# Mask analysis moved into the first attention, and the last stage's layer norms moved to other steps

### What is the reference?

```
x = x + tanh(g_xattn[0]) * attention0(layernorm(x), ctx)       # one head, 1601 keys, no mask
x = x + tanh(g_ffn[0])   * moe(layernorm(x))                   # 16 experts, top 2, and a shared expert
x = x + tanh(g_xattn[1]) * attention1(layernorm(x), ctx, mask) # 16 heads of 8; where mask == 0 the logit is -1e9
x = x + tanh(g_ffn[1])   * quantized_ffn(layernorm(x))         # rounded to 16 bits by the maximum of the whole tensor
```

### What does the change do?

build_setup is gone. Its constants and gates are made at the start of build_attend_moe's own streams, and the mask is requested behind the first image's keys, into a buffer (xg) that the experts use later. VectorE compares and reduces the mask after the first maximum (see_mask); TensorE counts the 400 tail keys only, and one flag for each query for the other 1201 keys, after the scores of the third half image (count_mask); VectorE judges it there (judge_mask), and the layer norm's transposes of image 2 wait for it, as they share a PSUM bank.

In build_tail_attention the layer norms of images 0 to 14 leave stage E and are appended to the slots of steps 17 and 18, one image per slot, its four operations spread over five slots; image 15 comes at the end. Their small tiles get one place for each image.

```
@@ -98,91 +98,6 @@
-def build_setup(nc, d, g):
...
@@ -252,6 +167,13 @@
         raw = [m.sb(f"qraw{i}", [P, FC, P]) for i in range(3)]
         bm, bs, bi = (m.sb("q" + n, [P, 3, FC * P // BLK]) for n in ("bm", "bs", "bi"))
 
+        early = xg[:].rearrange("p n c -> p (n c)")
+        mask_q = early[:, 0:TT * KEYS].bitcast(I32).rearrange("p (t k) -> p t k", t=TT)
+        seen = early[:, TT * KEYS:2 * TT * KEYS].bitcast(BF16)[:, 0:TT * KEYS].rearrange("p (t k) -> p t k", t=TT)
+        seen_any, seen_head = m.sb("seen_any", [P, TT, 2]), m.sb("seen_head", [P, 2], BF16)
+        tally, tally2, verdict = m.sb("tally", [1, TAIL + 2]), m.sb("tally2", [1, TAIL]), m.sb("verdict", [1, 8])
+        graw = m.sb("graw", [P, 4])
+
         sc = m.ps("sc", 4 * BANK)
         trb = [m.ps(f"tr{j}", BANK) for j in range(2)]
         pvb = m.ps("pv", BANK)
...
@@ -298,8 +220,11 @@
             sp.dma_start(wb[:], d["L0_xattn_b"].rearrange("(p a) -> p a", a=1)).then_inc(s["w_in"], 16)
             sp.dma_start(rwT[:], d["router_wT"]).then_inc(s["w_in"], 16)
             load_x(0)
+            sp.dma_start(graw[:, 0:2], d["g_xattn"].rearrange("(a n) -> a n", a=1).broadcast_to([P, 2])).then_inc(s["gate_in"], 16)
+            sp.dma_start(graw[:, 2:4], d["g_ffn"].rearrange("(a n) -> a n", a=1).broadcast_to([P, 2])).then_inc(s["gate_in"], 16)
             load_keysT(0)
             load_keys(0)
+            sp.dma_start(mask_q, d["mask"].rearrange("a b (t p) k -> p (a b t) k", p=P)).then_inc(s["mask_in"], 16)
             load_keysT(1)
             load_keys(1)
             for q in range(1, 4):
@@ -329,14 +254,25 @@
 
         @block.gpsimd
         def _(pool):
+            nc.gpsimd.memset(g["ident"][:], 0.0).then_inc(s["id_zero"], 1)
+            nc.gpsimd.memset(g["mhalf"][:], -0.5).then_inc(s["iota_done"], 1)
+            nc.gpsimd.memset(g["eps"][:], EPS).then_inc(s["iota_done"], 1)
+            nc.gpsimd.memset(g["identb"][:], 0.0).then_inc(s["id_zero"], 1)
+            pool.wait_ge(s["id_zero"], 2)
+            for t in (g["ident"], g["identb"]):
+                nc.gpsimd.affine_select(out=t[:], in_=t[:], compare_op=ALU.not_equal, fill=1.0, base=0,
+                                        pattern=[[-1, P]], channel_multiplier=1).then_inc(s["id_done"], 1)
+            nc.gpsimd.iota(g["iota_i"][:], pattern=[[1, NEXP]], base=0, channel_multiplier=0).then_inc(s["gp_const"], 1)
             nc.gpsimd.iota(tokid[:], pattern=[[P, NT]], base=0, channel_multiplier=1).then_inc(s["gp_const"], 1)
             nc.gpsimd.iota(region_i[:], pattern=[[REGION, NEXP]], base=0, channel_multiplier=0).then_inc(s["gp_const"], 1)
             nc.gpsimd.iota(kcol_i[:], pattern=[[0, 1]], base=0, channel_multiplier=1).then_inc(s["gp_const"], 1)
             nc.gpsimd.memset(lower[:], 1.0).then_inc(s["gp_const"], 1)
             nc.gpsimd.memset(cum[:, 0, :], 0.0).then_inc(s["b_cum"], 1)
-            pool.wait_ge(s["gp_const"], 4)
+            pool.wait_ge(s["gp_const"], 5)
             nc.gpsimd.affine_select(out=lower[:], in_=lower[:], compare_op=ALU.is_gt, fill=0.0, base=0,
                                     pattern=[[1, P]], channel_multiplier=-1).then_inc(s["gp_const"], 1)
+
+            pool.wait_ge(s["iota_done"], 2)
 
             def rstd(n, mv, ve, rs, mv_sem, out_sem, ch):
                 pool.wait_ge(mv_sem, n + 1)
@@ -401,13 +337,16 @@
         @block.tensor
         def _(pe):
             pe.wait_ge(s["w_in"], 48)
-            pe.wait_ge(s["gp_const"], 5)
+            pe.wait_ge(s["gp_const"], 6)
+            pe.wait_ge(s["id_done"], 1)
             pe.wait_ge(s["v_const"], 1)
 
             def ln_turn(b):
                 pe.wait_ge(s["a_xn"], b + 1)
                 wait(pe, s["b_lg"], b - 2)
                 wait(pe, s["a_q"], b)
+                if b == 2:
+                    pe.wait_ge(s["m_read"], 1)
                 for t in range(TT):
                     last = nc.tensor.transpose(misc[:, t * P:(t + 1) * P], a_xn[:, t, :], ident[:])
                 last.then_inc(s["a_xnT_ps"], 1)
@@ -496,11 +435,20 @@
                     last = nc.tensor.matmul(misc[:, t * NEXP:(t + 1) * NEXP], onesb[:], cum[:, i, :], start=False, stop=True)
                 last.then_inc(s["b_pre_ps"], 1)
 
+            def count_mask():
+                pe.wait_ge(s["a_q"], 2)
+                pe.wait_ge(s["m_head"], 1)
+                for t in range(TT):
+                    nc.tensor.matmul(misc[:, 0:TAIL], onesb[:], seen[:, t, KEYS - TAIL:KEYS], start=(t == 0), stop=(t == TT - 1))
+                nc.tensor.matmul(misc[:, TAIL:TAIL + 2], onesb[:], seen_head[:], start=True, stop=True).then_inc(s["m_cnt"], 1)
+
             ln_turn(0)
             query(0)
             for r in range(B + 2):
                 if r < B:
                     scores(2 * r)
+                if r == 1:
+                    count_mask()
                 if r >= 2:
                     route(r - 2)
                 if 1 <= r <= B:
@@ -617,6 +565,8 @@
 
         @block.scalar
         def _(act):
+            act.wait_ge(s["gate_in"], 32)
+            nc.scalar.activation(g["tgate"][:], graw[:], ACT.Tanh).then_inc(s["tanh_done"], 1)
             act.wait_ge(s["w_in"], 48)
 
             def ln_evac(b):
@@ -712,10 +662,12 @@
         def _(dve):
             nc.vector.memset(zeros[:], 0)
             nc.vector.memset(onesb[:], 1.0).then_inc(s["v_const"], 1)
-            dve.wait_ge(s["gp_const"], 5)
+            dve.wait_ge(s["gp_const"], 6)
             ch = Chain(dve, s["a_ch"], 0, 0)
             ch.mark(nc.vector.tensor_copy(region[:], region_i[:]))
             ch.mark(nc.vector.tensor_copy(kcol[:], kcol_i[:]))
+            ch.mark(nc.vector.tensor_copy(g["iota"][:], g["iota_i"][:]))
+            dve.wait_ge(s["tanh_done"], 1)
             ch.mark(nc.vector.tensor_scalar(gquart[:], tgate[:, 2:3], 0.25, None, ALU.mult))
             ch.mark(nc.vector.tensor_scalar(g["thalf"][:], tgate[:, 2:3], 0.5, None, ALU.mult))
             ch.sync()
@@ -829,11 +781,48 @@
                 ch.sync()
                 nc.vector.reciprocal(bi[:], bs[:]).then_inc(s["w3_bm"], 1)
 
+            def see_mask():
+                dve.wait_ge(s["mask_in"], 16)
+                nc.vector.tensor_scalar(seen, mask_q, 0.0, None, ALU.not_equal).then_inc(s["m_seen"], 1)
+                dve.wait_ge(s["m_seen"], 1)
+                nc.vector.tensor_reduce(seen_any[:, :, 0], seen[:, :, 0:KEYS - TAIL], AX.X, ALU.max).then_inc(s["m_any"], 1)
+                nc.vector.tensor_reduce(seen_any[:, :, 1], seen[:, :, KEYS - TAIL:], AX.X, ALU.max).then_inc(s["m_any"], 1)
+                dve.wait_ge(s["m_any"], 2)
+                nc.vector.tensor_tensor(g["any_q"][:], seen_any[:, :, 0], seen_any[:, :, 1], ALU.max)
+                nc.vector.tensor_copy(seen_head[:], seen_any[:, :, 0]).then_inc(s["m_head"], 1)
+
+            def judge_mask():
+                dve.wait_ge(s["m_cnt"], 1)
+                nc.vector.memset(g["bias_all"][:, TAIL:], MASKED)
+                nc.vector.tensor_scalar(g["bias_all"][:, 0:TAIL], misc[:, 0:TAIL], 0.0, MASKED, ALU.is_equal, ALU.mult)
+                nc.vector.tensor_copy(tally[:], misc[0:1, 0:TAIL + 2]).then_inc(s["m_read"], 1)
+                dve.wait_ge(s["m_read"], 1)
+                tail = tally[:, 0:TAIL]
+                ch.mark(nc.vector.tensor_scalar(tally2[:], tail, -1.0, float(S), ALU.mult, ALU.add))
+                ch.mark(nc.vector.tensor_reduce(verdict[:, 0:1], tally[:, TAIL:TAIL + 2], AX.X, ALU.add))
+                ch.mark(nc.vector.tensor_reduce(verdict[:, 1:2], tail, AX.X, ALU.add))
+                ch.sync()
+                ch.mark(nc.vector.tensor_tensor(tally2[:], tally2[:], tail, ALU.mult))
+                ch.sync()
+                ch.mark(nc.vector.tensor_reduce(verdict[:, 2:3], tally2[:], AX.X, ALU.add))
+                ch.sync()
+                ch.mark(nc.vector.tensor_tensor(verdict[:, 3:4], verdict[:, 2:3], verdict[:, 0:1], ALU.add))
+                ch.mark(nc.vector.tensor_scalar(verdict[:, 5:6], verdict[:, 1:2], 0.0, None, ALU.is_gt))
+                ch.sync()
+                ch.mark(nc.vector.tensor_scalar(verdict[:, 4:5], verdict[:, 3:4], 0.0, None, ALU.is_equal))
+                ch.sync()
+                ch.mark(nc.vector.tensor_tensor(g["tail_only"][:], verdict[:, 4:5], verdict[:, 5:6], ALU.mult))
+                ch.sync()
+
             for r in range(B + 2):
                 if r == 9:
                     weights_scale()
                 if r < B:
                     negmax(2 * r)
+                if r == 0:
+                    see_mask()
+                if r == 1:
+                    judge_mask()
                 if r >= 2:
                     logits(r - 2)
                 if 1 <= r <= B:
@@ -1423,7 +1412,7 @@
-        o_st, o_mv, o_ve, o_rs = sb("o_st", [P, TT, 6]), sb("o_mv", [P, TT, 2]), sb("o_ve", [P, TT]), sb("o_rs", [P, TT])
```

(26 more changed lines are left out.)

12 lines of the change are left out of this document (6 added, 6 removed).

### What did one profiled run look like?

The page is one execution under the profiler, slowest core; times in us unless marked ns, Lnnn a source line. Parts: engine busy times, 40 slices in busy tenths (PEclk is TensorE's granted clock), DMA queues, the critical chain, the costliest instruction groups (busy, mean ns, idle before and its releaser), DMA issues. The chain is left out here.

```text
span 1236.4 us, 20206 instructions
## 1 busy us (share of the span) xinstructions
PE 930.9 (75%) x6893; PEld 521.9 (42%) x6893; DVE 768.8 (62%) x1993; ACT 576.4 (47%) x1068; POOL 455.1 (37%) x664
## 2 busy tenths in 40 slices
PE   2598999999778777761379899999888988495008
PEld 1376777777657444440123333333333332152004
DVE  4365667776556333334277777888678775169794
ACT  0133333433212222224247666777566665369645
POOL 0113333552327772006365556556466432000000
PEclk9699999999979999995569888999799987798559
DMA  1956575545001234111323212233222110000002
GB/s 53 272 159 73 105 104 103 111 101 91 21 4 49 73 89 56 35 43 39 72 64 60 53 51 59 58 61 65 60 51 51 38 34 2 2 1 0 1 0 68
DMA packets 98905, 75.13 MB, mean 61 GB/s; under 512 B 13904, under 2 KB 93536, under 8 KB 98800
## 3 DMA queue, kind: packets, MB, share of 16 engines
q1 hardware_dynamic: 88016, 63.99, 23.2%
q0 software_dynamic: 10784, 9.80, 4.1%
HBM read 47.19 MB, written 9.77 MB: 46 GB/s over the span
## 5 line engine op out<-in xcount | busy, mean ns | idle before, releaser
L1766 DVE TENSOR_REDUCE t_mx<-t_s 128x1 f32<-128x400 f32 x512 | 267.9, 567 | 83.9 <-PE t_s L1575 79.7
L1689 ACT ACTIVATE t_pr<-t_t 128x512 f32<-128x512 f32 x384 | 208.0, 595 | 30.8 <-PE t_t L1599 24.9
L1575 PE MATMUL t_s<-t_K,t_Q 49*128 49x400 bf16 x512 | 96.7, 374 | 48.2 <-DVE t_mx L1766 36.3
L459 PE MATMUL pv<-ctxn,probsT 128*128 128x128 f32 (+1 forms) x832 | 115.5, 284 | 13.0 <-ACT probsT L643 13.0
L1616 PE MATMUL t_ot<-t_pr,t_V 128*32 128x256 f32 x1536 | 121.3, 422 | 0.5 <-ACT t_ots L1698 0.5
L459 PEld LDWEIGHTS pv<-ctxn,probsT 128*128 128x128 f32 (+1 forms) x832 | 105.0, 195 | 21.2 <-issue 19.7
L1509 POOL DMA_INDIRECT t_yg<-moe_out,yrow x64 | 62.7, 980 | 104.5 <-issue 104.5
L428 PE MATMUL sc<-ctxT,a_qT 128*128 128x512 f32 (+1 forms) x256 | 97.0, 523 | 3.5 <-ACT probs L635 2.5
L360 POOL DMA_INDIRECT moe_ids<-tokid,posi x64 | 63.2, 987 | 82.5 <-DVE posi L817 67.7
L398 POOL DMA_INDIRECT xg<-moe_in,slots x80 | 75.5, 944 | 35.2 <-issue 24.1
L1599 PE MATMUL t_t<-t_Q,t_K 51*128 51x256 bf16 x768 | 82.9, 297 | 2.2 <-ACT t_pr L1689 1.3
(11 more groups left out here) (277 smaller groups left out, 1728.1 us busy)
## 6 DMA issues: line engine op xcount, KB each, us to landing
ctxT<-in_ctxT SPq DMA_DIRECT2D x16, 800.5 KB, 6.8
ctxn<-in_ctx SPq DMA_DIRECT2D x16, 768.0 KB
t_K<-t_parts SPq DMA_DIRECT2D x192, 52.0 KB
t_Q<-t_parts SPq DMA_DIRECT2D x192, 32.0 KB
moe_out<-yb SPq DMA_DIRECT2D x40, 128.0 KB, 1.8
t_ct<-in_ctxT SPq DMA_DIRECT2D x16, 200.0 KB, 3.4
xs<-in_x SPq DMA_DIRECT2D x4, 512.0 KB, 7.4
gu_w<-in_gate_up_w SPq DMA_DIRECT2D x1, 2048.0 KB, 10.2
```

What stands on the lines that cost most here:

```text
L459: last = nc.tensor.matmul(pvb[:, 0:D], probsT[0:w, k, :], ctxn[b % 2][0:w, k, :], start=(k == 0), stop=(k == KT - 1))
L1575: mm = nc.tensor.matmul(sbank[(x + par) % 3][:, 0:TAIL], rows(Q[j], par, R_S)[:, p, q * P:(q + 1) * P], rows(K[j], par, R_S)[:, p, 0:TAIL] ...
L1689: nc.scalar.activation(dst, src, ACT.Exp).then_inc(s["t_exp"], 1)
L1766: nc.vector.tensor_reduce(mx[:, half, q, par, p % GRP:p % GRP + 1], sbank[(x + par) % 3][:, 0:TAIL], AX.X, ALU.max).then_inc(s["s_red"], 1)
```

### What were the times without the change?

| what | value |
|---|---|
| median of 3 runs | 1241.93 us (1235.52 to 1249.15) |
| profiled execution: time, span | 1238.14 us, 1236.4 us |
| mean granted TensorE clock | 0.877 |
| busy: PE, VectorE, ScalarE, GpSimd | 75%, 62%, 47%, 37% |
| VectorE from the counts of the mask to tail_only | 22.44 to 33.10 us |
| VectorE in image 0, idle before it copies the transposed probabilities | 1.73 us |
| the four norm operations of the last stage on VectorE, all 16 images | 7.6 + 3.8 + 9.6 + 6.6 us |
| out_norm (L1792) of two images eight steps apart | 816.32 and 1034.24 us |
| last maximum of stage S, last out_max | end 1038.44 us, end 1071.44 us |

### What did the forecast say?

TensorE, busy 37.06 of 40 us in the last stage, was taken to bound the loop's gain. 1242 us less 21 (start) and net 12 (loop 17, less 5 behind it) gave about 1209 us, 1194 to 1222 in 8 of 10 cases.

### What happened to the run time?

The kernel now needs 4.4% less time.

The changed kernel takes 1187.41 us (median of 3 runs, 1184.23 to 1192.03) against 1241.93 us; the ratio is 0.956, 95% interval 0.947 to 0.966. The profiled execution took 1192.03 us with a span of 1190.3 us, 46.1 us under the span of before. (It is the slowest of its three runs, and the profiled one of before lay 3.8 us under its median; so the medians are 54.5 us apart and the profiles 46.1.) The mean granted clock rose from 0.877 to 0.895.

A forecast was written before the change was run, and what follows sets the result against it.

The forecast's parts named there:

- The start: Opening up to the first attention: first layer norm 25 us earlier, less 3.6 us of mask work, about 21 us gained.
- a first layer norm 25 us earlier: Start, image 0: layer norm near 14 us instead of 39.06, with GpSimd standing still until 12.46 us.
- mask work that shows: Start: about 1.3 us of compare and reductions behind the first maximum, about 2.3 us of judging; 3.6 us together.
- The loop of maxima: Last stage: norms of 15 images leave the loop; 1.3 us won in each of 13 steps, 17 us.
- The steps without maxima: Last stage, where the moved norms reappear: 26 us of norms in a 23 us step, about 5 us longer.
- The rival: Whole kernel: TensorE alone sets the loop, norms cost 26 us after the last maximum, start returns 21; 1247 us; no separate chance.

### Why was the prediction wrong?

The direction was right, the size was not: 33 us were forecast (1209 us, at least 1194), 54.5 us came by the medians (1187.41 us), 46.1 us by the profiles. By the profiles about half of the gain is the start, which no longer waits for the mask (23.0 us at the first maximum of the last stage), and half is the loop of maxima (24.8 us), the part of the last stage in which VectorE takes maxima of attention scores: there TensorE's clock now hardly falls. The other 8.4 us between profiles and medians are spread of the executions: the profile of before lies 3.8 us under its median, that of after 4.6 us above.

**The start: 21 us forecast, 24.5 measured.** Forecast was a first layer norm 25 us earlier, less 3.6 us of mask work that shows. The mask work showed as forecast, 3.6 us: 1.3 us behind the first maximum (the scores of image 1 came 26.8 us earlier, 62.82 to 36.02 us) and 2.3 us in the judging. Too small was the 25, which was 28.1: GpSimd began its first select at 9.03 us and not at 12.46 us, which I had taken over. Why it stood still for 7.82 us and not 11.32 us ahead of that select is open, but it goes with the set-up block: in the kernels that keep the block it stood 10.4 to 11.8 us, in those without it 7.0 to 7.8 us. The Trainium skill ("GPSIMD Engine Reference", section 2.1 Instruction dispatch) tells of about 6 us for the first call of freshly loaded code, with no instruction visible; the rows fit a pause of that kind, but nothing here shows what filled it. With the mask change alone the kernel took 1217.9 us, ratio 0.982 [0.974, 0.990].

**The loop of maxima: 17 us forecast, 24.8 measured; this is the step that failed.** I took TensorE's busy time as a floor: in a window of 40 us it was busy 37.06 us, so at most about 2 us of a 27 us step could be won, and I took 1.3 us. That was wrong in its mechanism, because busy time is no fixed amount of work: TensorE's clock stood at its lower level in part of that loop, where the same multiplications count as busy for longer. In windows of the thirteen steps from the first to the fourteenth update of x, before and then after (length, busy us of PE, PEld, DVE, ACT, POOL with their instructions, granted clock, DMA share, GB/s), and in two rows of the kernel before, one at either clock level:

```profile
672.40:1026.40 354.00, 319.18 (x3390) 127.16 (x3387) 277.51 (x735) 237.56 (x502) 192.41 (x294) 0.92 0.23 53
655.00:981.60 326.60, 297.61 (x3392) 121.47 (x3388) 261.46 (x645) 235.98 (x502) 179.63 (x268) 0.99 0.27 57
...
715.95 1.93 PE L1616 MATMUL t_ot<-t_pr,t_V 128*32 128x256 f32 x16
...
722.12 1.07 PE L1616 MATMUL t_ot<-t_pr,t_V 128*32 128x256 f32 x16
```

The thirteen steps became 27.4 us shorter, 2.1 us each. Only 5.8 us of this is time in which TensorE no longer stands still (34.8 us before, 29.0 after). The other 21.6 us are less busy time with the same number of multiplications, at a clock of 0.99 instead of 0.92; the sixteen multiplications of one group take 1.93 us at the lower level and 1.07 us at the upper. So the standing still of TensorE, all that my sum could win back, was put at 17 us and gave about 6; the clock, which brought the most, was missing from the sum. That a term so wrong in its parts came within 8 us of the loop's gain is luck. I had the sign in the table of before (0.877 over the span), and the 40 us window hid it: its clock was 0.96, that of the thirteen steps 0.92. Ahead of the thirteen steps the loop lost 5.6 us, as the clock was low for longer in its opening (0.62 against 0.73), and behind them it gained 3.0 us. That opening took 62 to 70 us in the profiles of all eight kernels, and what sets it was not looked into.

What made it fall: VectorE's norm waited 1.52 us for a root that GpSimd took only after four transfers, and with 0.6 us of normalising and 0.4 us of a maximum TensorE then stood 1.05 and 0.58 us. The clock was down for a time in eight of the thirteen steps before, which took 26.8 to 30.5 us, and in one of them after; the five others of before took 25.5 to 26.6 us. The same two pauses stood in these five as well, so they do not bring the clock down each time.

Three runs bear on it. With GpSimd's root put ahead of the transfers and all norm work left in the loop, the thirteen steps took 327.4 us at clock 0.98 (whole kernel 0.981 [0.973, 0.989]): the work alone was not the price. With the changed kernel and only the wait put back they took 328.8 us at 0.98: neither was the wait alone, only both together. With the kernel before and about 2 us of useless multiplications set into the stall of each step they took 347.0 us at 0.97, though there was more to do; with the same multiplications elsewhere in the step 381.2 us at 0.91. In these runs the clock goes with the stall, not with the amount of work. The Trainium skill ("TensorE: Matmul & The Clock Gate", sections "HAM oscillation — how this bites in real kernels" and "A second HAM failure mode: psum-queue depth-cycling") describes loops whose clock falls again in each round behind a wait, and a kernel whose engine pauses often while cycling through PSUM banks. The trace agrees with the second: three banks of scores, pauses of 1.05 and 0.58 us, an engine 90% busy (319.18 of 354.00 us), and a clock that was down for a time in eight of the thirteen steps.

**The steps without maxima: +5 us forecast, +0.7 us measured.** I read VectorE's room there from a window that began 18 us before the loop's end (17.53 of 40 us busy). The stretch itself, 32.9 us long, had VectorE busy 6.88 us; the moved norms raised that to 25.25 of 33.6 us, and the stretch grew by only 0.7 us.

**The rival**, that TensorE alone sets the loop, the norms are paid in full at the end, and the kernel needs 1247 us, was wrong in both halves: the loop shrank and the end grew by 0.7 us.

What stays open: why the same pauses bring the clock down in some steps and not in others. The eighth of the thirteen steps is the longest or the second longest in each of the eight kernels (26.4 to 30.9 us); in every one TensorE stands 0.67 to 2.48 us in it for the transfer of the maxima's row (t_Q<-t_nmp), and why that transfer is late there is open. With the mask change alone the kernel took 0.982 and with the norms alone 0.986 of the time before; the product, 0.968, is a little above the 0.956 of both together, and the intervals do not tell whether the two help each other.

### What carries over to other kernels?

A column that shows TensorE nearly full bounds a change only at the clock of that row: look at the granted clock of the whole stretch, not of one window in it, and at what the same multiplications take in other places, before calling it the limit. When a small operation in an in-order list waits for another engine, look at what that engine was given first; here the exchange of two entries on GpSimd, with no work moved, gave the whole gain of the thirteen steps (327.4 us against 326.6 with the norms moved, 354.0 before). Read the room of a stretch from a window that lies wholly in it.

### What did the runs show of the hardware?

In the kernel before, TensorE's clock fell to its lower level behind a pair of pauses of 1.05 and 0.58 us, in an engine that was otherwise busy; with a pause of 0.54 us in the same place it stayed up there (0.98 over the thirteen steps). The length of a pause did not decide alone. The same pair, before the rows at 738.13 and 739.42 us, left the clock at 1.00 from 736 to 746 us. With both changes a single pause of 1.25 us, before the row at 683.16 us, left it at 1.00; with the norms alone moved one of 1.19 us, before the row at 702.79 us, was followed by a stretch at 0.50 from 704.7 us on.

Steps of the kernel before with one fall behind the pair mostly took 28.1 to 28.3 us, steps without any mostly 25.5 to 25.6 us: about 2.5 us for each fall. Some 2 us of useless multiplications in those pauses brought the clock of the thirteen steps from 0.92 to 0.97, and their time from 354.0 to 347.0 us. For the whole kernel the ratio was 0.987 [0.975, 0.999], with medians only 0.4% apart.
